# Moving the halves of the projections and their norms in the first attention section

### Which function is being tuned?

```python
xn = _layernorm(x)
s = _L0_attn_ref(xn, ...)          # this section: causal attention, H = 16, Dh = 64, T = 2048
g = _silu(_L0_ffn_ref(xn, ...))    # six nodes, each with projections and full attention of 8 heads
return x + s * g
# in _L0_attn_ref:
q, k, v = split_heads(x @ Wq + bq), split_heads(x @ Wk + bk), split_heads(x @ Wv + bv)
att = softmax(where(causal, einsum('bhtd,bhsd->bhts', q, k) / sqrt(Dh), -inf))
o = einsum('bhts,bhsd->bhtd', att, v)
y = layernorm(o @ Wo + bo) * gamma + beta
```

### Which lines change?

Before, a group placed at iteration `at` had its halves at `at` and `at + 1` and its norm at `at + 3`, all behind the scores of that iteration. Eight groups stood five iterations apart in each head. Now the halves stand at the even iterations `at` and `at + 2`, between values and scores, and the norm at `at + 3`, an odd one, behind the scores. The groups begin at tiles 4, 12, 16, 20, 24, 28, 32 and 36, in a slightly different order. VectorE evicts one iteration later than before, and takes the maximum first in its iteration.

```diff
-    HEAD_GROUPS = [("k", 0), ("q", 2), ("k", 1), ("q", 3), ("k", 2), ("k", 3), ("q", 4), ("q", 5)]
+    HEAD_GROUPS = [("q", 2, 4), ("k", 0, 12), ("q", 3, 16), ("k", 1, 20), ("k", 2, 24), ("k", 3, 28), ("q", 4, 32),
+                   ("q", 5, 36)]
...
-            for n, (kind, b) in enumerate(HEAD_GROUPS):
+            for kind, b, at in HEAD_GROUPS:
                 if h == 7 and (kind == "k" or b >= 4):
                     continue
                 what = ("k", h + 1, b) if kind == "k" else ("q", h + b // 4, b % 4)
-                out.append((what, 40 * h + 5 * n))
+                out.append((what, 40 * h + at))
...
-                for at in (i - 0, i - 1, i - 3,):
+                for at in (i - 0, i - 2, i - 3,):
...
-                    c0, c1 = {0: (0, 4), 1: (4, 8), 3: (0, 0)}[i - at]
+                    c0, c1 = {0: (0, 4), 2: (4, 8), 3: (0, 0)}[i - at]
...
                 for k in old:
                     if is_diag(*seq[k]):
                         diagonal_sum(k)
+                if i >= 0 and i % 2 == 0:
+                    portion(i)
                 if i + 1 < n:
                     scores(i + 1)
-                if i >= 0:
+                if i % 2:
                     portion(i)
...
-                if i >= 2 and i - 2 in starts:
-                    kind, h, b = starts[i - 2]
+                if i >= 4 and i - 4 in starts:
+                    kind, h, b = starts[i - 4]
+                    if kind == "q":
+                        q_length(("l", h, b))
+                    else:
+                        k_length(("l", h, b), h, b)
+                if i >= 3 and i - 3 in starts:
+                    kind, h, b = starts[i - 3]
                     if kind == "q":
                         q_out(("l", h, b))
...
-                if i >= 4 and i - 4 in starts:
-                    kind, h, b = starts[i - 4]
-                    if kind == "q":
-                        q_length(("l", h, b))
-                    else:
-                        k_length(("l", h, b), h, b)
```

### What did one profiled run look like?

The page is one execution under the profiler, slowest core; times in us unless marked ns, Lnnn a source line. Parts: engine busy times, 40 slices in busy tenths (PEclk is TensorE's granted clock), DMA queues, the critical chain, the costliest instruction groups (busy, mean ns, idle before and its releaser), DMA issues.

```text
span 4119.7 us, 69128 instructions; the slowest of 8 cores (4115.1 to 4119.7 us)
## 1 busy us (share of the span) xinstructions
PE 3900.5 (95%) x20317; PEld 1718.1 (42%) x20317; DVE 2254.7 (55%) x4640; ACT 2610.7 (63%) x2961; POOL 125.1 (3%) x177
## 2 busy tenths in 40 slices
PE   6888899999999999999999999999999999999996
PEld 3222234444444444444444444444444443444433
DVE  4567641666623666425666236665246664256666
ACT  3678843888805889216889008886128893149995
POOL 1000000000000000000000000000000000000001
PEclk9999999999999999999999999999999999999998
DMA  7300115213144012354031353031250041400416
GB/s 149 42 1 1 22 44 87 32 16 52 32 81 61 18 24 38 85 85 66 16 56 27 103 67 48 17 51 27 62 82 15 19 89 33 87 11 6 81 33 103
DMA packets 188759, 202.73 MB, mean 49 GB/s; under 512 B 131718, under 2 KB 131894, under 8 KB 187704
## 3 DMA queue, kind: packets, MB, share of 16 engines
q0 software_dynamic: 47824, 99.63, 16.9%
q1 hardware_dynamic: 140352, 98.59, 10.4%
q10 hardware_dynamic: 232, 0.10, 0.0%
HBM read 234.98 MB, written 62.91 MB: 72 GB/s over the span
## 4 chain that ended last, share of the span: by engine, by line
PE 77%; issue 10%; ACT 8%; DVE 3%; DMA 1%; ACTq 0%; DVEq 0%; POOL 0%; POOLq 0%
PE pt L623 15%; PE pt L826 13%; PE pt L597 11%; PE pt L844 11%; PE pt L525 9%; PE pt L533 6%; ACT att L1093 5%; PE pt L932 3%; PE pt L630 3%; PE pt L695 1%; ACT lnt L1049 1%; PE pt L718 1%; ACT slots L1093 1%; DMA wu<-aWv 1%; PE pt L860 1%
## 5 line engine op out<-in xcount | busy, mean ns | idle before, releaser
L1093 ACT ACTIVATE att<-pt,negM 128x1024 bf16<-128x1024 f32 x1536 | 1647.2, 1114 | 446.0 <-PE pt L826 236.7
L826 PE MATMUL pt<-qh,kh 128*128 128x512 bf16 x3072 | 912.3, 379 | 59.7 <-ACT att L1093 55.4
L844 PE MATMUL pt<-att,slots 128*128 128x512 bf16 x3072 | 912.9, 379 | 4.3 <-ACT att L1093 2.5
L1488 DVE TENSOR_TENSOR tre<-att 128x1024 bf16<-128x1024 bf16 x768 | 528.6, 688 | 252.5 <-ACT att L1093 231.9
L826 PEld LDWEIGHTS pt<-qh,kh 128*128 128x128 bf16 x3072 | 283.1, 97 | 466.0 <-issue 168.2
L525 PE MATMUL pt<-slots,wx 128*128 128x512 bf16 x1792 | 460.9, 380 | 2.2 <-DVE stat L1369 1.1
L1491 DVE TENSOR_TENSOR tre<-tre 128x1024 bf16<-128x1024 bf16 x576 | 398.7, 692 | 61.8 <-DVE tre L1488 2.3
L844 PEld LDWEIGHTS pt<-att,slots 128*128 128x128 bf16 x3072 | 276.3, 97 | 297.5 <-issue 12.4
L533 PE MATMUL pt<-slots,ksl 128*128 128x512 bf16 x1536 | 390.7, 378 | 0.0
L1026 ACT ACTIVATE slots<-pt,beT 128x1024 bf16<-128x1024 f32 x56 | 62.5, 1115 | 509.3 <-PE pt L623 509.3
L1093 ACT ACTIVATE slots<-pt,negM 128x1024 bf16<-128x1024 f32 (+1 forms) x320 | 297.6, 986 | 89.8 <-PE pt L695 73.4
(11 more groups left out here) (180 smaller groups left out, 3445.5 us busy)
## 6 DMA issues: line engine op xcount, KB each, us to landing
slots<-n_sp SPq DMA_DIRECT2D x40, 512.0 KB, 14.3
wv<-fWe POOLq DMA_DIRECT2D x24, 512.0 KB, 18.8
wx<-fWq POOLq DMA_DIRECT2D x24, 512.0 KB, 8.8
wu<-fWv POOLq DMA_DIRECT2D x24, 512.0 KB, 14.8
wu<-fWo POOLq DMA_DIRECT2D x24, 512.0 KB, 10.6
n_sp<-slots SPq DMA_DIRECT2D x24, 512.0 KB, 2.6
wek_sp<-fWe POOLq DMA_DIRECT2D x5, 2048.0 KB, 30.3
wv<-fWk POOLq DMA_DIRECT2D x20, 512.0 KB, 8.8
```

The lines of the kernel that those rows point to most:

```text
L826: m = t.matmul(out[:, r * 512:(r + 1) * 512], kh[:, hb * T + kc * 128:hb * T + (kc + 1) * 128], qbuf(u), start=True, stop=True)
L844: m = t.matmul(pO[ui % 2], sl(Aof[tag], kc * 1024 + h * 128, 128), a[:, r * 512:(r + 1) * 512], start=(kc == 0), stop=(kc == 15))
L1093: exd.tell(s.activation(a, src, AF.Exp, bias=negM[:, nm:nm + 1], scale=0.125 if tag == "l" else 1.0), (u, p))
L1488: trd.tell(v.tensor_tensor(part if k else whole, tile(i - 1), tile(i), ALU.add), seq[i])
```

### How long did it take before?

| what | value |
|---|---|
| time, median of 3 runs | 4121.38 us |
| profiled execution, span of its slowest core | 4119.7 us |
| PE, ACT, DVE busy in the whole span | 95%, 63%, 55% |
| PE, ACT, DVE busy from 200 to 240 us | 33.91, 32.47, 28.42 us |
| the same, 560 to 600 us (dense stage) | 40.00, 13.25, 19.28 us |
| granted clock, 160 to 520 us | 1.00 |
| granted clock, 520 to 560 us | 0.83 |
| a query half that recurs once a head | 254.26, 306.43, 357.90, 409.63 us |

### Faster or slower?

Slower: a run takes 1.3% more time than it did.

The kernel takes 4176.5 us after the change, against 4121.3 us before: a ratio of 1.0134 with a 95% interval of 1.0121 to 1.0146. The profiled execution has a span of 4175.2 us, 55.5 us above the one of before.

The account below looks back on a forecast made before the run. The prediction took each group's way through PSUM half-bank pF as the bound: eight groups 48 us plus 8.5 make 56.5 us a head against 51.7, 4.8 us in seven heads, about 34 us; 4155 us, range 4115 to 4190.

Parts of the forecast that it names:

- The chain and its length: First attention section: each group passes PSUM half-bank pF before the next begins, taking no less than about 6.0 us per four tiles.
- an extra of 0.3 us: On VectorE, a pairwise sum ahead of the eviction would lengthen each group's way through pF by 0.3 us or more.
- seven of the eight groups followed after four tiles: In each head of the first attention section, seven of eight groups now follow each other after four tiles.
- Per head: First attention section: eight groups 48 us plus eight tiles without a group 8.5, so 56.5 us a head against 51.7.
- What goes away in TensorE's changes between kinds of matmul: First attention section: PE time between kinds of matmul goes away, perhaps 0.7 us a group, possibly returning ScalarE idle time.

### Why was the prediction right in direction and range, and what it mis-sized?

**The main cause.** The change makes the kernel 55 us slower, because it lets six of eight projection groups in each head be followed by the next after only four tiles, and they all pass one PSUM half, from which a group takes 5.9 to 6.2 us to the start of the next. Four tiles took 5.2 us before (51.7 us a head of 40 tiles); now the six intervals take 36.75 us where the clock is full instead of 31.0, while the two of eight tiles take 20.65 us as before (20.7). That is 5.7 us in each of seven heads, 40 us. The other 16 us go with a lower granted clock of TensorE. With the groups moved to these starts (and into their slightly different order) and nothing else changed, the kernel took 4194.6 us, 74 us more than before. The rest of the change (halves two iterations apart and ahead of the scores, maximum first on VectorE) gives 18 of these back. That the way through the PSUM half is what counts was shown by lengthening it: a second maximum of 0.69 us in each group made the changed kernel's four-tile intervals 0.58 us longer and the kernel 35.2 us; in the kernel before, whose groups stand five tiles apart, it cost 21.6 us, and of the eight intervals in a head only the four grew at whose end TensorE then waited for the maximum. The clock is not the main cause: with the halves put back behind the scores it stayed at 0.99, and the kernel still took 4168.6 us.

**The chain and its length: right.** The forecast added up a group from rows of the kernel before: half to half 2.0, half to norm 2.6, norm to the next half 1.4, 6.0 us in all. After the change the three parts of one undisturbed group are 1.96 us (344.22 to 346.18), 2.93 us (to 349.11) and 1.32 us (to 350.43). The middle one is longer by 0.35 us because the eviction starts 1.51 us after the second half instead of 1.15: VectorE is still at a pairwise sum (from 347.08, for 0.69 us). The forecast named this as an extra of 0.3 us and left it out of its sum. The mean of the six four-tile intervals in a head is 6.13 us, so 0.13 us each were missed. One count was wrong: the forecast had seven of the eight groups followed after four tiles, and there are six. It did no harm to the sum, which gave the two intervals of eight tiles 12.0 + 8.5 = 20.5 us; they took 20.65.

**Per head: mis-sized by 3 us.** The forecast was 56.5 us a head against 51.7; the heads took 59.74 us on average (a query group recurs at 194.16 and 552.61 us, six heads apart) against 51.72 (202.62 to 461.24, five heads). Seven heads times 8.0 us are the 56 us. Of the 3.2 us missed, 0.9 are in the sum for full clock: 36.75 us for the six intervals of four tiles, and 10.72 (493.85 to 504.57) and 9.93 (303.65 to 313.58) for those of eight, 57.4 us. The other 2.3 us a head, some 16 us in the seven, go with the granted clock. The range of 4115 to 4190 us reached from 6 us faster to 69 us slower, so that the result lies in it says little; that the way through the PSUM half was read to within 0.13 us says more.

**The clock: left out.** The forecast had no term for it. The section ran at a granted clock of 1.00 before on the profiled core (0.99 on cores 0 and 3); afterwards its mean was 0.94, as it fell from 2.4 GHz to 1.2 GHz for some 4 us about twice a head. One fall came after 2.5 us in which TensorE was busy for 1.32 us, but 20 us later the same 1.32 us came without a fall. A four-tile interval with a fall in it took 7.5 instead of 6.14 us. The Trainium skill, in "TensorE: Matmul & The Clock Gate", section "HAM oscillation — how this bites in real kernels", describes idle stretches of TensorE, there its waits for DMA, that lower its clock, so that the work behind them runs slowly. The traces agree on the slow work (1.76 us for four matmuls that otherwise take 1.02), but show only short gaps ahead of it: the longest of TensorE from 200 to 520 us was 1.53 us. What makes the clock fall here stays open. No run held the clock fixed, so the 16 us are read from the intervals and not isolated.

**What goes away in TensorE's changes between kinds of matmul: not seen as time.** The forecast named perhaps 0.7 us a group that might come back. It put no such gain in its sum, rightly: with the halves put back behind the scores, at the same starts, the kernel took 4168.6 us, no slower than with them ahead, and at full clock a head took 57.7 us against 57.4. Where the way through the PSUM half sets the pace, TensorE's time is spent waiting either way: 55.6 us before the norms with the halves put back, 32.8 us in the changed kernel, 200 to 520 us. How much of the 18 us between the moved starts alone and the whole change it makes was not isolated.

**Slack in the kernel before: overrated.** Ahead of the experiments its least chain was taken to be 5.2 us and to leave over a microsecond free in each interval. Doubling the maximum there should then have cost 0 to 10 us and cost 21.6 us. The chain's members were read right, but VectorE's own queue (sums that wait for exponentials, ahead of the maximum) makes the real chain longer than the sum of its shortest members: with the old order and four-tile starts, the maximum began 2.14 us after the norm instead of 0.58, and the interval was 6.83 us where I had 5.3. Where no sums stood ahead, the 5.3 were right: with starts four and six tiles apart in the old order, the interval over tiles 0 to 3, all on the diagonal, took 5.27 us.

**Why starts with the same mean distance don't help.** Starts four and six tiles apart, on average as far apart as before, did not free the kernel: 4153 us in the old order, 4165 us with the halves two apart behind the scores, 4188 us with them ahead. I had counted 6.5 us for six tiles, but the kernel before needs 7.8. A short interval loses what the way through the PSUM half takes beyond four tiles' 5.2 us, and a long one has hardly anything to give back: at full clock, short and long intervals of a head took 24.1 and 29.9 us in the old order and 25.9 and 31.2 us with the halves two apart behind the scores, against 20.7 and 31.0 us by the kernel before's mean of 1.29 us a tile.

**What the chain alone doesn't explain.** The way through the PSUM half has no fixed length: some of these short intervals take 7.5 us at full clock. In one of them (319.29 to 326.81, halves two apart behind the scores) the second half starts 3.6 us after the first instead of 2.0, because between them stand the last diagonal tiles of a unit, whose values wait for masks on VectorE, and the unit's sums; the starts of the change leave such tiles of the first two units free. A group also holds back the scores behind it. TensorE takes its matmuls in order, so a norm one iteration after the second half stops everything until VectorE has squared: 48.6 us in 300 us with the halves behind the scores at these starts, 19.6 us in the same stretch before (10.6 + 9.0). The Trainium skill says in "PSUM — Partial Sum Buffer", section "Engine vs sequencer instructions", that matmuls start and complete in program order; these waits agree. How much of the time the waits before the norms make was not isolated, and why the halves ahead of the scores cost 23 us at these starts and nothing at full clock at those of the change stays open.

### What carries over to other kernels?

When side work passes one buffer through two engines and back, add up its way from the first write to the release before you set its pitch, and take the order of the second engine's queue into the sum: a shortest-case sum of members is a lower bound. If the pitch is shorter than that sum, it is the sum that sets the pace, and rearranging the first engine only moves its waits. Keep the distances even: a short one loses time that the long one beside it cannot return. Where the sum nearly fits, a job ahead in the second engine's queue already costs, as the doubled maximum did in the kernel before.

### What did the runs show that I had not expected?

The parts of the change work against each other. The starts alone cost 74 us, and together with the reordering 55, so the order by itself helps at these starts (4195 to 4177 us), while at the spaced starts it costs 35 us (4153 to 4188 us). Spacing with the same mean distance is not neutral either: starts four and six tiles apart cost 33 us against starts every five.

The section also lost clock. The granted clock fell to 0.62 and 0.69 over 2.5 us stretches though TensorE was still busy for 236 of the 300 us from 200 to 500 us (253 before, at 1.00). The busy share alone doesn't decide it: with the halves put back behind the scores it was busy for 231 us, and the clock stayed at 0.99. The falls come back at the same places: in the same group every second head (170, 290, 409 and 529 us) and in the eight-tile stretch of a head (201, 262, 320, 382 and 440 us).
